# New slots for the jobs and side works of a graph-attention kernel, and tables of its own for the first step

## The diff under test

The tables that place jobs and side works are rewritten; the first step no longer takes the tables of layer 0 and of the next graph, but one of its own; the last step's table is placed anew as well. One wait on ScalarE before a split of `query` or `key` (for the scores that still read the old contents) is added, and the split of the next x also waits for the last `value` job. The work itself, the banks of the ring, the lags between the stages of a unit and all instructions' shapes are as before.

```diff
@@ -23,51 +23,57 @@
 
 
 LAYER0_JOBS = [
-    (0.5, "query", 1), (1, "key", 1), (3, "value", 0), (3.25, "value", 1), (3.5, "value", 2), (6.5, "value", 3),
-    (8.25, "query", 2), (8.75, "key", 2), (19.5, "query", 3), (20, "key", 3)]
+    (0, "value", 0), (0.25, "value", 1), (1.5, "value", 2), (2.5, "query", 1), (4.25, "key", 1), (6, "query", 2),
+    (8.5, "value", 3), (8.5, "key", 2), (16.5, "query", 3), (19.25, "key", 3)]
 
 LAYER1_JOBS = [
-    (6.5, "out_product", 0), (6.75, "out_product", 1), (10, "x1_transpose", 0), (10.5, "x1_transpose", 1),
-    (12.5, "hop0", 0), (12.75, "hop0", 1), (14.25, "hop0", 2), (14.75, "hop0", 3), (15.5, "hop12", 0),
-    (15.5, "source_score", 0), (16, "hop12", 1), (20, "hop12", 2), (21, "hop12", 3), (22.25, "diffuse2", 0),
-    (22.5, "diffuse2", 1), (24, "diffuse2", 2), (24.25, "diffuse2", 3), (26.25, "diffuse1", 0),
-    (26.5, "diffuse1", 1), (26.75, "diffuse1", 2), (28.5, "diffuse1", 3)]
+    (6.5, "out_product", 0), (7.75, "out_product", 1), (10, "x1_transpose", 0), (10.5, "x1_transpose", 1),
+    (12.25, "hop0", 0), (12.75, "hop0", 1), (14.5, "hop0", 2), (14.75, "hop0", 3), (15.5, "hop12", 0),
+    (15.5, "source_score", 0), (16, "hop12", 1), (18, "hop12", 2), (20.25, "hop12", 3), (22, "diffuse2", 0),
+    (22.75, "diffuse2", 1), (24.25, "diffuse2", 2), (24.5, "diffuse2", 3), (26, "diffuse1", 0),
+    (26, "diffuse1", 1), (26.25, "diffuse1", 2), (26.5, "diffuse1", 3)]
 
 NEXT_JOBS = [
-    (26.75, "query", 0), (29.25, "key", 0)]
+    (26.75, "query", 0), (30.4, "key", 0)]
 
 LAYER0_SIDE = [
-    (0, "edge_exp", 2), (0, "edge_mask", 2), (1, "edge_exp", 3), (2, "edge_sum", 2), (2, "edge_sum", 3),
-    (3, "edge_mask", 3), (15, "head_split", 0), (24, "head_split", 1), (30, "head_split", 2),
-    (31, "keep_value", 0)]
+    (1, "edge_exp", 2), (1, "edge_sum", 2), (3, "edge_mask", 2), (4, "edge_sum", 3), (5, "edge_exp", 3),
+    (6, "edge_mask", 3), (15, "head_split", 0), (22, "head_split", 1), (27, "keep_value", 0),
+    (30, "head_split", 2)]
 NEXT_SIDE = [
-    (20, "x_split", 0), (24, "x_split", 1), (25, "edge_sum", 0), (27, "edge_sum", 1), (28, "edge_exp", 0),
-    (30, "edge_exp", 1), (31, "edge_mask", 0), (31, "edge_mask", 1)]
+    (21, "x_split", 0), (24, "x_split", 1), (27, "edge_sum", 0), (29, "edge_exp", 0), (31, "edge_sum", 1),
+    (31, "edge_mask", 0), (31, "edge_exp", 1), (31, "edge_mask", 1)]
 LAYER1_SIDE = [
-    (5, "head_split", 3), (7, "stats0", 0), (7, "stats0", 1), (8, "moments0", 0), (10, "normalize0", 0),
-    (16, "edge_score", 0), (16, "alpha_exp", 0), (17, "edge_score", 1), (17, "alpha_exp", 1),
-    (17, "alpha_split", 0), (18, "edge_score", 2), (19, "alpha_exp", 2), (19, "edge_score", 3),
-    (20, "alpha_split", 1), (20, "alpha_exp", 3), (20, "alpha_split", 2), (22, "alpha_split", 3),
+    (5, "head_split", 3), (7, "stats0", 0), (8, "stats0", 1), (8, "moments0", 0), (10, "normalize0", 0),
+    (16, "edge_score", 0), (16, "edge_score", 1), (16, "alpha_exp", 0), (16, "edge_score", 2),
+    (17, "alpha_exp", 1), (17, "edge_score", 3), (17, "alpha_exp", 2), (17, "alpha_split", 0),
+    (19, "alpha_split", 1), (20, "alpha_exp", 3), (21, "alpha_split", 2), (21, "alpha_split", 3),
     (25, "hop1_split", 0), (25, "hop1_split", 1), (29, "moments1", 0), (31, "normalize1", 0)]
 
 FIRST_JOBS = [
-    (5.25, "att_product", 0)]
+    (0, "value", 0), (1.25, "value", 1), (3, "value", 2), (3.25, "query", 1), (5, "key", 1),
+    (5.75, "att_product", 0), (6.5, "value", 3), (6.75, "query", 2), (11.25, "key", 2), (18, "query", 3),
+    (19, "key", 3), (27.25, "query", 0), (28.25, "key", 0)]
 FIRST_SIDE = [
-    (1, "setup_hop12", 0), (8, "setup_hop12", 1), (8, "setup_hop0", 0), (9, "setup_out", 0),
-    (13, "setup_out", 1), (17, "setup_hop0", 1), (20, "setup_out", 2), (24, "setup_out", 3)]
+    (0, "edge_exp", 2), (0, "edge_sum", 2), (0, "edge_exp", 3), (1, "edge_mask", 2), (2, "setup_hop12", 0),
+    (3, "edge_mask", 3), (5, "edge_sum", 3), (6, "setup_out", 0), (11, "setup_out", 1), (13, "setup_hop0", 0),
+    (13, "setup_out", 2), (14, "head_split", 0), (16, "setup_hop0", 1), (18, "setup_out", 3),
+    (21, "setup_hop12", 1), (23, "x_split", 0), (24, "head_split", 1), (25, "x_split", 1), (26, "keep_value", 0),
+    (29, "edge_sum", 0), (30, "edge_exp", 0), (30, "head_split", 2), (31, "edge_exp", 1), (31, "edge_mask", 0),
+    (31, "edge_mask", 1), (31, "edge_sum", 1)]
 
 LAST_JOBS = [
-    (5, "out_product", 0), (8.5, "out_product", 1), (10.75, "x1_transpose", 0), (11.75, "x1_transpose", 1),
-    (12.75, "hop0", 0), (13, "hop0", 1), (13.5, "hop0", 2), (14.5, "hop0", 3), (16.75, "source_score", 0),
-    (21.5, "hop12", 0), (22.75, "hop12", 1), (23.25, "hop12", 2), (23.5, "hop12", 3), (23.75, "diffuse2", 0),
-    (24.5, "diffuse2", 1), (25, "diffuse2", 2), (25, "diffuse2", 3), (27.75, "diffuse1", 0),
-    (28.25, "diffuse1", 1), (28.75, "diffuse1", 2), (30.25, "diffuse1", 3)]
+    (6.25, "out_product", 0), (8.5, "out_product", 1), (9.25, "x1_transpose", 0), (9.75, "x1_transpose", 1),
+    (11.75, "hop0", 0), (13.25, "hop0", 1), (13.75, "hop0", 2), (14.75, "hop0", 3), (16, "source_score", 0),
+    (19.25, "hop12", 0), (20.75, "hop12", 1), (20.75, "hop12", 2), (23, "hop12", 3), (23, "diffuse2", 0),
+    (23.5, "diffuse2", 1), (24, "diffuse2", 2), (25.25, "diffuse2", 3), (27.4, "diffuse1", 0),
+    (28.25, "diffuse1", 1), (28.75, "diffuse1", 2), (30.9, "diffuse1", 3)]
 
 LAST_SIDE = [
-    (0, "head_half", 0), (4, "head_half", 1), (8, "stats0", 0), (9, "stats0", 1), (9, "moments0", 0),
-    (10, "normalize0", 0), (13, "edge_score", 0), (14, "edge_score", 1), (15, "edge_score", 2),
-    (15, "alpha_exp", 0), (19, "edge_score", 3), (19, "alpha_exp", 1), (19, "alpha_split", 0),
-    (21, "alpha_exp", 2), (22, "alpha_split", 1), (23, "alpha_exp", 3), (24, "alpha_split", 2),
+    (4, "head_half", 0), (7, "head_half", 1), (7, "stats0", 0), (9, "stats0", 1), (9, "moments0", 0),
+    (9, "normalize0", 0), (13, "edge_score", 0), (14, "edge_score", 1), (15, "alpha_exp", 0),
+    (17, "alpha_split", 0), (18, "alpha_exp", 1), (20, "edge_score", 2), (20, "edge_score", 3),
+    (21, "alpha_exp", 2), (22, "alpha_split", 1), (22, "alpha_split", 2), (22, "alpha_exp", 3),
     (24, "alpha_split", 3), (25, "hop1_split", 0), (26, "hop1_split", 1), (31, "moments1", 0),
     (31, "normalize1", 0)]
 
@@ -90,10 +96,11 @@
 
 
     def __init__(self, layer0, layer1, following, first=False, last=False):
-        jobs = ((LAYER0_JOBS if layer0 else []) + (LAYER1_JOBS if layer1 and not last else []) +
-                (NEXT_JOBS if following else []) + (FIRST_JOBS if first else []) + (LAST_JOBS if last else []))
-        side = ((LAYER0_SIDE if layer0 else []) + (LAYER1_SIDE if layer1 and not last else []) +
-                (NEXT_SIDE if following else []) + (FIRST_SIDE if first else []) + (LAST_SIDE if last else []))
+        if first or last:
+            jobs, side = (FIRST_JOBS, FIRST_SIDE) if first else (LAST_JOBS, LAST_SIDE)
+        else:
+            jobs = (LAYER0_JOBS if layer0 else []) + (LAYER1_JOBS if layer1 else []) + (NEXT_JOBS if following else [])
+            side = (LAYER0_SIDE if layer0 else []) + (LAYER1_SIDE if layer1 else []) + (NEXT_SIDE if following else [])
         self.last = last
         self.jobs = sorted(jobs, key=lambda j: j[0])
         self.layer0, self.layer1 = layer0, layer1
@@ -775,7 +782,7 @@
                 elif name == "x_split":
                     x_turned_loaded.wait(act, s, 1, 16, back=-1)
                     if plan.layer0:
-                        job_done.wait(act, s, plan.order["key", HEADS // 2 - 1] + 1)
+                        job_done.wait(act, s, max(plan.order["key", HEADS // 2 - 1], plan.order["value", NT - 1]) + 1)
                 elif name == "hop1_split":
                     hop1_written.wait(act, s, 2 * index + 2)
                     job_done.wait(act, s, plan.order["diffuse2", NT - 1] + 1)
@@ -790,6 +797,13 @@
                         job_done.wait(act, s, plan.order["out_product", 1] + 1)
                 if name == "hop12":
                     nc.scalar.activation(hop1[:, index, :], bank[plan.bank[name, index]][:, 0:D], ACT.Copy)
+                if name in ("query", "key"):
+                    if index >= 2:
+                        scores_done.wait(act, s, 2 * NT * (index - 1))
+                    elif index == 0 and s >= 0:
+                        scores_done.wait(act, s, 2 * NT * (HT - 1))
+                    elif s > 0:
+                        scores_done.wait(act, s, UNITS, back=1)
                 high, _ = parts(name, index)
                 nc.scalar.activation(high, whole(plan, name, index), ACT.Copy).then_inc(high_written.sem, 1)
```

## The computation

```python
def reference(x, adj, nodemask, ...):          # x (16, 512, 256), adj (16, 512, 512)
    # layer 0
    q, k, v = heads_of(x @ W_qkv)
    dots = where(m2, einsum('bhid,bhjd->bhij', q, k) * 64 ** -0.5, -big)
    attn = softmax(dots) * 0.33 + 0.33 * where(m2, adj, 0) + 0.33 * exp(-where(m2, adj, big))
    x = layernorm(x + heads_joined(einsum('bhij,bhjd->bhid', attn, v)) @ W_out + b_out)
    # layer 1
    Xw = x @ Wv + bv
    e = leaky_relu((Xw @ aw[:d])[:, None, :] + (Xw @ aw[d:])[:, :, None] + ab, 0.2)
    alpha = adj * exp(e)
    transition = alpha / (sum(alpha, -1) + 1e-12)
    H, Xk = 0, x
    for k in range(3):
        H = H + Xk @ Wk[k] + bk[k]
        Xk = transition @ Xk
    return layernorm(x + relu(H))
```

## The kernel as it stood

| what | before |
|---|---|
| time, median of 3 runs | 1590.77 us (1589.1 to 1592.0) |
| the profiled execution: own time, span | 1591.06 us, 1589.3 us |
| TensorE busy (PE), share of the span | 1496.4 us, 94% |
| VectorE busy (DVE) | 1291.2 us, 81% |
| ScalarE busy (ACT) | 1084.9 us, 68% |
| GpSimd busy (POOL) | 373.2 us, 23% |
| mean granted TensorE clock | 0.975 |
| first and last start of `mask_columns` (L936, once per graph, 16 times) | 20.4 us, 1438.5 us |

### Profiler output for the unedited kernel

The page is one execution under the profiler, slowest core; times in us unless marked ns, Lnnn a source line. Parts: engine busy times, 40 slices in busy tenths (PEclk is TensorE's granted clock), DMA queues, the critical chain, the costliest instruction groups (busy, mean ns, idle before and its releaser), DMA issues.

```text
span 1589.3 us, 29525 instructions
## 1 busy us (share of the span) xinstructions
PE 1496.4 (94%) x10120; PEld 1143.9 (72%) x10120; DVE 1291.2 (81%) x3876; ACT 1084.9 (68%) x2430; POOL 373.2 (23%) x322
## 2 busy tenths in 40 slices
PE   7899999999999999999999999999999999999986
PEld 5567777676777777777777777777777777777765
DVE  6979878798897978879688797988879798797864
ACT  5768676676766768667686766767667686676843
POOL 1014112131221313113141121313213141131301
PEclk9999999999999999999999999999999999999999
DMA  6011010111102011010110101111010110100100
GB/s 209 8 42 41 28 49 21 56 41 55 28 14 69 28 56 41 28 42 28 55 41 28 49 21 60 37 55 34 21 55 28 56 41 27 43 28 14 41 14 14
DMA packets 45203, 65.34 MB, mean 41 GB/s; under 512 B 3584, under 2 KB 23680, under 8 KB 45056
## 3 DMA queue, kind: packets, MB, share of 16 engines
q1 hardware_dynamic: 45056, 63.46, 12.9%
HBM read 55.06 MB, written 8.39 MB: 40 GB/s over the span
## 4 chain that ended last, share of the span: by engine, by line
PE 44%; DVE 28%; issue 22%; ACT 4%; POOL 1%; DMA 1%; SPq 0%; DVEq 0%; ACTq 0%; POOLq 0%
DVE probs L970 12%; PE job_bank L501 10%; PE job_bank L502 8%; PE job_bank L503 8%; PE score_bank L684 6%; PE out_bank L720 6%; PE turned_bank L694 5%; DVE x_lo L988 2%; DVE exp_bias L953 1%; DVE row_inv L962 1%; DVE head_lo L988 1%; DVE y L1053 1%; DVE k_lo L988 1%; POOL edge_lo L1159 1%; DVE stats L1034 1%
## 5 line engine op out<-in xcount | busy, mean ns | idle before, releaser
L953 DVE CUSTOM_DVE_ANT_0 probs<-score_bank,column_bias,row_neg_scale 128x512 f32<-128x512 f32 x512 | 381.6, 745 | 146.2 <-issue 145.5
L856 ACT ACTIVATE probs<-probs,exp_bias 128x512 f32<-128x512 f32 x512 | 368.9, 720 | 150.7 <-DVE exp_bias L953 150.0
L970 DVE SCALAR_TENSOR_TENSOR probs<-probs,row_inv,edge_row 128x512 f32<-128x512 f32 x512 | 437.0, 853 | 0.0
L864 ACT ACTIVATE turned<-turned_bank 128x512 f32<-128x512 f32 x512 | 302.5, 591 | 152.9 <-PE turned_bank L694 152.8
L694 PE MATMUL turned_bank<-ident,probs 128*128 128x128 f32 x2048 | 288.5, 277 | 5.4 <-ACT turned L864 5.4
L694 PEld LDWEIGHTS turned_bank<-ident,probs 128*128 128x128 f32 x2048 | 238.8, 142 | 55.1 <-issue 31.7
L1154 POOL TENSOR_TENSOR edge_row<-edge_row,adj_row 128x512 f32<-128x512 f32 x64 | 91.7, 1434 | 505.8 <-ACT edge_row L808 505.8
L720 PE MATMUL out_bank<-turned,value 128*64 128x256 f32 x1536 | 186.9, 385 | 1.1 <-DVE head_lo L988 1.1
L684 PE MATMUL score_bank<-k_hi,q_hi 64*128 64x512 f32 x512 | 130.3, 504 | 58.2 <-DVE exp_bias L953 53.0
L501 PE MATMUL job_bank<-hop_hi,edge_hi 128*128 128x258 f32 (+1 forms) x480 | 142.6, 297 | 6.1 <-POOL edge_lo L1159 6.1
L720 PEld LDWEIGHTS out_bank<-turned,value 128*64 128x64 f32 x1536 | 101.6, 136 | 58.9 <-issue 15.7
(11 more groups left out here) (180 smaller groups left out, 3125.1 us busy)
## 6 DMA issues: line engine op xcount, KB each, us to landing
adj_row<-in_adj_dram SPq DMA_DIRECT2D x16, 1024.0 KB, 6.6
adj_t<-in_adj_t_dram SPq DMA_DIRECT2D x64, 256.0 KB, 2.6
x_turned<-in_x_t_dram SPq DMA_DIRECT2D x16, 512.0 KB, 4.6
mix<-in_x_dram SPq DMA_DIRECT2D x16, 512.0 KB, 3.8
out_dram<-y SPq DMA_DIRECT2D x15, 512.0 KB, 3.1
adj_t<-in_L_gnn_W_qkv_dram SPq DMA_DIRECT2D x2, 512.0 KB, 5.9
mask_in<-in_nodemask_dram SPq DMA_DIRECT2D x16, 64.0 KB, 3.5
edge<-in_L_gnn_W_qkv_dram SPq DMA_DIRECT2D x1, 512.0 KB, 8.2
```

The source lines that it names most:

```text
L856: nc.scalar.activation(half, half, ACT.Exp, bias=exp_bias[:, u % 2:u % 2 + 1], scale=-1.0, accum_out=row_sum[:, i:i + 1]).then_inc(exp_wri ...
L864: nc.scalar.activation(turned[:, u % 2, :, i * P:(i + 1) * P], turned_bank[u % 2][:, :].rearrange("p (j i) -> p j i", j=NT), ACT.Copy).the ...
L953: nc.vector.tensor_tensor_reduce(out=unit_probs(s, u), in0=score_bank[u % 2][:, :], in1=column_bias[:, :], scale=row_neg_scale[:, i:i + 1] ...
L970: nc.vector.scalar_tensor_tensor(out=unit_probs(s - back, u), in0=unit_probs(s - back, u), scalar=row_inv[:, i:i + 1], in1=edge_row[:, til ...
```

## Expected

The prediction took TensorE to bound the steady steps, waiting mostly for VectorE to empty the score banks. Its terms, 20 + 15 + 3 - 6 = 32 us saved, gave 1559 us, range 1537 to 1581 us.

## Measured

The edit saved 2.5% of the run time.

| what | before | after |
|---|---|---|
| time, median | 1590.83 us (1589.1 to 1592.0, 4 runs) | 1551.19 us (1549.38 to 1551.91, 4 runs) |
| ratio to before | | 0.975, interval 0.9733 to 0.9767 |
| profiled execution: own time, span | 1591.06, 1589.3 us | 1549.38, 1547.6 us |
| TensorE busy | 1496.4 us, 94% | 1478.1 us, 96% |
| mean granted TensorE clock | 0.975 | 0.995 |

The kernel became 39.6 us faster, 2.5%. The profiled execution of the kernel after is the fastest of its four; the other three took 1551.0 to 1551.9 us at a mean clock of 0.991 to 0.992, so in them the clock was low for longer; where, no trace shows. The last row is taken between the next graph's first score pairs, which wait at a step's end: (1436.64 - 89.40) / 14 before, (1395.74 - 86.75) / 14 after.

A forecast was written before the change was run, and what follows sets the result against it.

The forecast's parts named there:

- The end wait falls from 2.58 to about 1.2 us by the key's move, 20 us.: TensorE's wait for unit 31 at each step's end: key product behind last score pair saves 1.3 us, 20 over 15 boundaries.
- VectorE's own 3.4 us stay: VectorE's gapless stretch before the step's end, unit 30 through unit 31, was taken to keep its 3.4 us.
- The clock gives 1 us a step, 15 us.: TensorE's clock, 0.55 after the end-of-step gap: if the shorter gap no longer lowers it, about 1 us a step, 15 in all.
- The first step saves 3 us.: First step, VectorE 90% busy: its own table can save only some 3 us.
- New waits cost 6 us, as four diffusion products stand together.: Steady steps: four diffusion products' readers fall into one VectorE slot; 6 us set against the gain for new waits.
- The other side, 1605 us, by a second wait of 2 us in every step,: Readers delay units 28 and 29; 2 us wait at score pair 30 lowers the clock: about 1605 us; chance of slower 0.09.

## Review

### Why the prediction was right

The prediction gave 1559 us (1537 to 1581); measured were 1551.2 us against 1590.8, 39.6 us less where 32 were forecast. The direction and the main cause were right. One attribution was wrong: the works on the edge tiles, which move in the same diff, were priced at nothing. Of the other terms one came out as forecast although its working was too short, one is not clear of chance, and one charge lay in another place.

**The main cause.** Two groups of moves, each of which needs the other for its full worth: the next graph's key product goes behind the last score pair of a step, and the works on the edge tiles, with the copy of the values, get out of the way of VectorE around the step's end. These moves alone, with all other jobs left where they were, gave 1547.5 us, which is the whole gain and a little more. The key's move alone gave 1565.4 us (25.7 us), everything else without it 1582.0 us (8.8 us under 1590.8), together less than the 39.6 us of the whole change. Which of the edge works count, and what they are worth without the key's move, was not tried.

**What it does.** At each step's end the next graph's first score pair waits until VectorE has emptied the last two score banks (units 30 and 31). With the key's product before the last pair, VectorE idled for 1.70 us and then TensorE for 2.57 us. With the product behind it, both work at once. In the steady steps the wait fell to 1.00 us, and in the profiled execution TensorE's clock, which had gone to 0.50 behind each gap, stays at 1.00.

**Step by step.**

- *The end wait falls from 2.58 to about 1.2 us by the key's move, 20 us.* It fell to 1.00 us, at 14 of the 15 boundaries (at the first, the first step's own table leaves the key's product in front, and the wait was 1.92 us): 14 x 1.57 = 22 us, the size forecast. But the key's move alone left a wait of 1.65 us, about 13 us in all, so the size came out with the help of moves that the prediction had priced at nothing; that much is luck. The step that failed is that VectorE's own 3.4 us stay. The key's low part (0.69 us) leaves that stretch with the key's product, and after the whole change it is 2.76 us. With the key's move alone it is 3.43 us, because the edge addition between units 30 and 31, now in the low part's place, comes to lie beside an addition on GpSimd and takes 1.40 us instead of 0.78. With one edge sum moved as well the addition was 0.73 us again and the wait 1.00 us.
- *The clock gives 1 us a step, 15 us.* The mechanism was right. Nine matmuls in the old gap whose results nobody reads, which shorten no wait, held the clock at 1.00 and made the kernel before 14.9 us faster. The working was too short, though: it took 0.9 us from the window of 668 to 670 us, while the half clock had begun in the window before:

```profile
666.00:668.00 2.00, 1.60 (x7) 0.92 (x7) 2.00 (x6) 1.84 (x4) 0.12 (x1) 0.60 0.00 0
```

  At 0.60 this window lacks another 0.8 us. Without waits and added work a step took 90.85 us with the gap filled, instead of 92.42. The half clock thus cost 1.6 us a step, 22 us in 14 steps; in the filled kernel 0.55 us a step of it went again into a new wait for ScalarE.
- *The first step saves 3 us.* In the profiled execution it saved 2.65 us (the first of the end waits stands at 86.75 instead of 89.40 us). The kernel with only the steady steps' key put back has the same first step and reached that point at 88.84 us, 0.56 us earlier than before, mostly because the clock fell behind a gap, at 54 us, that did not lower it in the other execution. So the saving is 0.6 to 2.7 us, and that its own table did it was not tried by itself.
- *New waits cost 6 us, as four diffusion products stand together.* In waits the charge was too high: none opened at the last score pair, and the other waits of a step are 1.29 us where they were 1.24. 0.65 and 0.43 us went; 0.33, 0.18 and 0.62 us came, the last for ScalarE's copy. In the steady steps that one appears neither in the old order of the products, with the key and the edge works moved, nor in the new order with the key in its old slot; why it comes with both, no run shows. The new order was not free either: a step with it takes 93.50 us, with the key and edge works alone 93.26, which is 3.4 us in 14 steps.
- *The other side, 1605 us, by a second wait of 2 us in every step,* did not come here, but such a wait is possible: with the key's move and the second edge sum alone put behind the step's end, a wait of 2.24 us opened before the second score pair, and the time was 1590.9 us, no gain at all.

Sum per steady step: 1.5 us of waits and 1.6 us of clock, less 0.3 us by which TensorE's work outside waits is longer after (93.39 - 2.29 = 91.10 us) than in the filled kernel with the old order (90.85), make 2.8 us; 96.23 - 93.39 measured. The 0.3 us go with the other moves, not with the key's and the edge works': with those two alone that work is 93.26 - 2.62 = 90.64 us. Which of the other moves it is was not tried.

**VectorE beside GpSimd.** With the key's move alone the slowed addition began 0.44 us after GpSimd's (654.87 and 654.43 us) and ended 0.55 us after it; in the kernel after, GpSimd's edge sum is over at 644.84 (643.50 + 1.34 us), and the addition from 645.98 takes 0.73 us. This is the same all over the trace: with the key's move alone 105 additions began while GpSimd worked on a 128x512 tile, and each ended 0.54 to 0.56 us after GpSimd did, having taken 0.97 to 1.77 us. With the key and the edge works moved there are 105 such additions as well, in a kernel that is 17.9 us faster: what counts is whether one of them stands where TensorE waits. The Trainium skill, "SBUF — State Buffer", section "SBUF: two separate sides", says that VectorE and GpSimd share a pair of ports as a lock held for a whole instruction, and that an operation of VectorE with two inputs in SBUF, or in a two-port mode, waits if an operation of GpSimd began first. The additions agree, in that they run on until after GpSimd's end; what is left then, 0.55 us, is less than their usual 0.73. That it is this port, and not something else that the two share, no run here shows.

### What to carry to other kernels

When one engine waits at a hand-over for another that is working without a gap, look at what that other engine waited for just before: work of the first that it does not need can go behind the hand-over, and both waits shrink. Price a gap on TensorE with the half clock behind it: here 1.6 us a step on top of 2.57. Before moving a side work on GpSimd, see which VectorE instruction it will run beside, on both sides of the hand-over; a move that mends one end can cost more at the other.

### What the runs showed of the hardware

- The clock's answer to a gap was not the same each time. Behind 2.57 us it fell at all 15 boundaries of the kernel before; behind 2.24 us, in the kernel with one edge sum moved, in five of 14 steps; behind 1.65 us, with the key's move alone, in five of 14; behind 1.29 and 1.00 us never. It was not fixed by the program either: the kernel after and the one with the steady steps' key put back share their first step, with gaps of 1.92 us that end at about 54 us and at 87 to 89 us. In the one the clock fell behind the second gap only (0.50 at 88 to 90 us), in the other behind the first only (0.51 at 56 to 58 us).
- The price of a fall differed as well. Of the 14 steps of the kernel before, eleven took 95.8 to 96.0 us and three 97.3; in those three the clock stayed at 0.50 for longer.
- Nine added matmuls of 128x512 a step, whose results nobody reads, made the kernel before 14.9 us faster.
- Beside a GpSimd addition of 1.3 to 1.5 us, VectorE instructions of 0.73 and 0.41 us took 1.40 and 1.50 us. `negated_scores`, which reads one of its two tiles from a score bank, took its usual 0.74 to 0.75 us beside GpSimd too.
